# Pre-layer-norm block on one core: maxima five units ahead, a new order of the gate and up loads and splits, the last output projection in four banks, the layer-norm transposes inside the down products

### What does this kernel compute?

```python
def _L0_attn_ref(x, Wq, bq, Bq, Aq, ...):            # x: 4 x 512 x 512, f32
    q, k, v = [_split(lora_linear(x, W, b, B, A))]     # 16 heads of 32, LoRA of rank 16
    attn = softmax(einsum('bhqd,bhkd->bhqk', q, k) * SCALE)
    return lora_linear(merge(einsum('bhqk,bhkd->bhqd', attn, v)), Wo, bo, Bo, Ao)

def _L0_ffn_ref(x, w_gate, w_up, w_down):            # 512 -> 2048 -> 512
    h = silu(x @ w_gate) * (x @ w_up)
    h_sparse = _sparsify_2to4(h)                       # the 2 largest of each 4 neighbours by size
    return h_sparse @ w_down

x = x + _L0_attn_ref(_layernorm(x), ...)
x = x + _L0_ffn_ref(_layernorm(x), ...)
```

### What was edited?

`AHEAD` goes from 4 to 5; the transpose of the maxima and the row's DMA come one unit sooner. The four `gu_raw` loads follow each other at the start of step 13, ahead of the stores of x2, and two of the four roundings (and the VectorE subtractions) move into step 14. The last output projection writes tiles 2 and 3 to the banks `ps_o` and `ps_x` (the new `project_o_tail`) and no longer to the two projection banks a second time. TensorE does both gate halves of (1, 2) and (1, 3), then both up halves; ScalarE takes the silus of step 1 ahead of the rounding of step 0's h. The second layer norm's transposes for steps 2 and 3 stand between the first two and the last two tiles of the down product.

```diff
-AHEAD = 4
+AHEAD = 5
...
-    for t in range(TT):
-        use(("o", TT * LAST + t), t % 2)
+    for t in range(2):
+        use(("o", TT * LAST + t), t)
...
@@ sync
+                if n == GROUPS * LAST + 1:
+                    for j in range(1, J):
+                        load_gu(0, j)
...
-                    if b == LAST:
-                        for j in range(1, J):
-                            load_gu(0, j)
                     load_x_in(b + 2)
...
-                bank, before = PJ["o", NT - 1]
-                sp.wait_ge(pj_ready[bank], before + 1)
+                sp.wait_ge(o_tail_ready[1], 1)
@@ tensor
+            def project_o_tail(t):
+
+                if t == 2:
+                    pe.wait_ge(o_evac, NG)
+                else:
+                    pe.wait_ge(recip_done, 4 * NG)
+                at = slice(t * P, (t + 1) * P)
+                for g in range(GROUPS):
+                    mm = three((ps_o, ps_x)[t - 2][:], oT_hi[:, g, at], oT_lo[:, g, at], w_hi[3][:, g, :],
+                               w_lo[3][:, g, :], g == 0, g == GROUPS - 1)
+                mm.then_inc(o_tail_ready[t - 2], 1)
...
-                project(("k", 2), i)
+                if i < KT:
+                    project(("k", 2), i)
...
-                    if u == UNITS - 3 and n + 1 < NG:
+                    if u == UNITS - 4 and n + 1 < NG:
                         transpose_max(n + 1)
...
                     if q < 2 and t >= 2:
-                        pe.wait_ge(ln_done, TT * (BATCHES + q + 3))
+
+                        pe.wait_ge(ln_done, TT * (BATCHES + q + 2) + t + 1)
...
-            for t in range(TT):
+            for t in range(2):
                 if t < 2:
                     pe.wait_ge(silu_done, 3 + t)
                 for g in range(GROUPS):
                     project_o(("o", TT * LAST + t), g)
+            for t in range(2, TT):
+                project_o_tail(t)
+            for part in range(2):
+                for j in range(2, J):
+                    gate_or_up(1, j, part)
             for q in range(1, STEPS):
-                c = q % BATCHES
-                for j in range(2 if q == 1 else 0, J):
-                    gate_up(q, j)
+                if q > 1:
+                    for j in range(J):
+                        gate_up(q, j)
                 if q in (1, 2):
+                    down(q - 1, range(2))
                     transpose_ln2(q + 1)
-                if q == 2:
-                    pe.wait_ge(ln_done, TT * 2 * BATCHES)
-                down(q - 1)
+                    down(q - 1, range(2, TT))
+                else:
+                    down(q - 1)
@@ scalar
-                    if u == UNITS - 2 and n + 1 < NG:
+                    if u == UNITS - 3 and n + 1 < NG:
                         max_row(n + 1)
...
                     if n == GROUPS * LAST + 1:
-                        if u in (4, 9, 10, 11):
-                            gu_hi_part(0, (4, 9, 10, 11).index(u))
+                        if u in (4, 11):
+                            gu_hi_part(0, u // 8)
...
                     if n == GROUPS * LAST + 2:
+                        if u in (1, 6):
+                            gu_hi_part(0, 2 + u // 6)
...
-                if q:
+                if q > 1:
                     gate(q, 0)
                     gate(q, 1)
...
-                    wait_ready(act, ("o", NT - 2))
-                    wait_ready(act, ("o", NT - 1))
+                    gate(1, 0)
+                    gate(1, 1)
+
+                    for t in range(2):
+                        wait_ready(act, ("o", TT * LAST + t))
+                        act.wait_ge(o_tail_ready[t], 1)
@@ vector
+                if b == LAST and t >= 2:
+                    dve.wait_ge(o_tail_ready[t - 2], 1)
+                    nc.vector.tensor_tensor(dst, (ps_o, ps_x)[t - 2][:], x_res[:, t % 2, :], ALU.add)\
+                        .then_inc(o_tail_free[t - 2], 1)
...
-                        if u in (11, 14):
-                            gu_lo_part(0, 2 + (u - 11) // 3)
+                        if u in (2, 11):
+                            gu_lo_part(0, 2 + u // 11)
...
             product(1, 0)
+            product(1, 1)
             add_o(LAST, 2)
-            product(1, 1)
             add_o(LAST, 3)
```

More of the change, by code:

```diff
@@ L189, in block_kernel @@
         sum_ready, recip_done = sem("sum_ready"), sem("recip_done")
+        o_tail_ready, o_tail_free = [[sem(f"o_tail_{what}{t}") for t in range(2)] for what in ("ready", "free")]
         o_evac, o_norm = sem("o_evac"), sem("o_norm")
@@ L580, in _, with gate_or_up, gate_up @@
                         sums(n - 1)
-                    if u == UNITS - 3 and n + 1 < NG:
+                    if u == UNITS - 4 and n + 1 < NG:
                         transpose_max(n + 1)
-            def gate_up(q, j):
+            def gate_or_up(q, j, part):
                 at = J * q + j
                 s, c = divmod(q, BATCHES)
[L588 to L597, removed]
-                    else:
[L599 to L602, removed]
+                if part == 0:
+                    pe.wait_ge(gu_lo_done[j], s + 1)
+                    if s == 0 and j == 0:
+                        pe.wait_ge(ln_done, TT * (BATCHES + c + 1))
+                if at < J + 2:
+                    if j == 0:
+                        pe.wait_ge(exp_done, UNITS * NG - 1 + part)
+                    else:
+                        pe.wait_ge(silu_done, part + 1)
+                else:
+                    pe.wait_ge((silu_done, h_ready)[part], at - 1)
+                for k in range(KT):
+                    mm = half_of_gate_up((ps_gate, ps_up)[part][j % 2], j, part, c, k)
+                mm.then_inc((gate_ready, up_ready)[part], 1)
+            def gate_up(q, j):
+                gate_or_up(q, j, 0)
+                gate_or_up(q, j, 1)
             def transpose_ln2(c):
                 for t in range(TT):
[L606 to L609, removed]
+                    if c == 2 and t < 2:
+                        pe.wait_ge(o_tail_free[t], 1)
                     if c == LAST and t < 2:
@@ L614, in transpose_ln2, with down @@
                     transpose_x(BATCHES + c, t, ps_ln2[t % 2])
-            def down(q):
+            def down(q, tiles=range(TT)):
                 s, c = divmod(q, BATCHES)
-                pe.wait_ge(dn_lo_done, s + 1)
-                for t in range(TT):
+                for t in tiles:
+                    pe.wait_ge(dn_lo_done, s + 1)
                     split = q + 1 + (t if q == STEPS - 1 else 0)
@@ L623, in down @@
                     if q == 0 and t < 2:
-                        wait_free(pe, ("o", TT * LAST + 2 + t))
+                        wait_free(pe, ("o", TT * LAST + t))
                     if q < 2 and t >= 2:
-                        pe.wait_ge(ln_done, TT * (BATCHES + q + 3))
+                        pe.wait_ge(ln_done, TT * (BATCHES + q + 2) + t + 1)
                     if q:
@@ L913, in _ @@
                     gate(q, 3)
-                if q in (1, 2):
-                    for t in range(TT):
-                        ln_hi(BATCHES + q + 1, t, ps_ln2[t % 2], xn2T_hi[q + 1])
                 size(q, 2)
@@ L923, in _ @@
                     gu_hi_part(s + 1, 3)
+                if q in (1, 2):
+                    for t in range(TT):
+                        ln_hi(BATCHES + q + 1, t, ps_ln2[t % 2], xn2T_hi[q + 1])
                 if q:
@@ L1014, in add_o @@
                 key = ("o", TT * b + t)
-                src = wait_ready(dve, key)
                 dve.wait_ge(x_res_ready, TT * b + t + 1)
                 dst = y[LAST][:, t, :] if b == LAST else x_res[:, t % 2, :]
-                freed(nc.vector.tensor_tensor(dst, src[:], x_res[:, t % 2, :], ALU.add), key)
+                if b == LAST and t >= 2:
+                    dve.wait_ge(o_tail_ready[t - 2], 1)
+                    nc.vector.tensor_tensor(dst, (ps_o, ps_x)[t - 2][:], x_res[:, t % 2, :], ALU.add)\
+                        .then_inc(o_tail_free[t - 2], 1)
+                else:
+                    src = wait_ready(dve, key)
+                    freed(nc.vector.tensor_tensor(dst, src[:], x_res[:, t % 2, :], ALU.add), key)
             def gu_lo_part(s, j):
```

### What does the profiler show before the change?

One profiled execution on the slowest core, in us unless ns is written; L12 is line 12 of the kernel. 1 busy time (PEld: TensorE's weight loads), 2 busy tenths in 40 slices (PEclk: granted clock), 3 DMA queues, 4 the chain that ended last, 5 costly groups with the idle time before them and its releaser, 6 DMA issues.

```text
span 1036.7 us, 11993 instructions
## 1 busy us (share of the span) xinstructions
PE 977.8 (94%) x4400; PEld 707.4 (68%) x4400; DVE 659.8 (64%) x947; ACT 357.7 (35%) x573; POOL 309.2 (30%) x239
## 2 busy tenths in 40 slices
PE   4998999999999999699889999999999999999997
PEld 2675466555565665355568788888888888888886
DVE  4478787778787878575657555664456644666435
ACT  2235455545554555345322232211322213222120
POOL 4226566766676667667110000000000000000000
PEclk9999999999999999799989999999999999999999
DMA  6353223253334324420120120100201002010112
GB/s 223 77 148 102 62 62 83 72 140 75 74 80 125 82 68 101 146 82 1 41 101 1 41 82 1 41 1 1 82 1 41 0 1 82 1 41 1 41 41 81
DMA packets 27288, 65.39 MB, mean 63 GB/s; under 512 B 4768, under 2 KB 5024, under 8 KB 25440
## 3 DMA queue, kind: packets, MB, share of 16 engines
q1 hardware_dynamic: 26592, 64.25, 21.7%
q10 hardware_dynamic: 640, 0.39, 0.1%
HBM read 31.99 MB, written 7.34 MB: 38 GB/s over the span
## 4 chain that ended last, share of the span: by engine, by line
PE 87%; DVE 4%; DMA 4%; issue 2%; ACT 1%; ACTq 0%; SPq 0%; DVEq 0%
PE bank L348 23%; PE bank L349 22%; PE bank L350 21%; PE bank L484 6%; PE bank L451 6%; PE bank L464 5%; DMA stack<-row_max 3%; PE bank L434 2%; PE bank L497 2%; PE bank L440 2%; DVE neg_max L975 1%; DMA lora_raw<-lora_in 1%; DMA gu_raw<-w_gu_in 1%; DVE recip L999 0%; DVE xnT_lo L961 0%
## 5 line engine op out<-in xcount | busy, mean ns | idle before, releaser
L975 DVE TENSOR_REDUCE neg_max<-bank 128x1 f32<-128x512 f32 x256 | 172.1, 676 | 97.8 <-PE bank L464 97.7
L828 ACT ACTIVATE probs<-bank 128x512 f32<-128x512 f32 x256 | 152.7, 598 | 196.9 <-PE bank L451 191.8
L713 POOL TENSOR_TENSOR p_sum<-p_sum,probs 128x512 f32<-128x512 f32 x128 | 174.6, 1386 | 25.0 <-ACT probs L828 24.2
L348 PE MATMUL bank<-xn2T_hi,gu_hi 128*128 128x512 f32 x384 | 150.3, 391 | 2.6 <-ACT silu L883 2.6
L349 PE MATMUL bank<-xn2T_lo,gu_hi 128*128 128x512 f32 x384 | 150.1, 391 | 0.0
L350 PE MATMUL bank<-xn2T_hi,gu_lo 128*128 128x512 f32 x384 | 150.0, 391 | 0.0
L1126 DVE TENSOR_TENSOR h<-bank,silu 128x512 f32<-128x512 f32 x60 | 41.4, 689 | 163.9 <-PE bank L350 163.7
L713 POOL TENSOR_TENSOR p_sum<-probs 128x512 f32<-128x512 f32 x64 | 83.5, 1325 | 138.6 <-ACT probs L828 138.6
L451 PE MATMUL bank<-stack 97*128 97x512 f32 x256 | 108.3, 423 | 17.2 <-DMA stack<-row_max 10.9
L883 ACT ACTIVATE silu<-bank 128x512 f32<-128x512 f32 x64 | 38.1, 598 | 193.6 <-PE bank L350 193.6
L464 PE MATMUL bank<-stack 96*128 96x512 f32 x256 | 103.6, 406 | 1.2 <-DVE neg_max L975 1.2
(11 more groups left out here) (109 smaller groups left out, 1583.6 us busy)
## 6 DMA issues: line engine op xcount, KB each, us to landing
stack<-qk_parts SPq DMA_DIRECT2D x192, 128.0 KB, 2.3
gu_raw<-w_gu_in SPq DMA_DIRECT2D x16, 512.0 KB, 3.5
x_in<-x_in SPq DMA_DIRECT2D x8, 512.0 KB, 4.6
x_res<-x_in SPq DMA_DIRECT2D x16, 256.0 KB, 3.0
dn_raw<-w_down_in SPq DMA_DIRECT2D x4, 1024.0 KB, 4.8
x_dram<-x_res SPq DMA_DIRECT2D x12, 256.0 KB, 2.0
x_in<-x_dram SPq DMA_DIRECT2D x6, 512.0 KB, 4.8
y<-x_dram SPq DMA_DIRECT2D x3, 1024.0 KB, 4.9
```

Source lines behind the costliest of these rows:

```text
L348: nc.tensor.matmul(dst, a_hi, b_hi, start=first, stop=False)
L713: nc.gpsimd.tensor_tensor(p_sum[:, j, :], a, probs[:, kt % 2, j, :], ALU.add)\
L828: nc.scalar.activation(probs[:, kt % 2, j, :], ps_s[u % 2][:], ACT.Exp, scale=SCALE)\
L975: nc.vector.tensor_reduce(neg_max[:, n % 2, i:i + 1], ps_m[i % 2][:], AX.X, ALU.max, negate=True)\
```

### How long did it take before?

| | before |
|---|---|
| median of three, us | 1042.09 (1036.9 to 1043.99) |
| profiled execution, its own time, us | 1038.54 |
| its span, us | 1036.7 |
| TensorE busy | 977.8 us, 94% |
| VectorE busy | 659.8 us, 64% |
| ScalarE busy | 357.7 us, 35% |
| GpSimd busy | 309.2 us, 30% |
| mean granted clock | 0.982 |

### Did it help?

Run time went down by 2.8%.

The time is 1009.52 us (1009.15 to 1010.9, four runs) against 1040.6 us (1036.9 to 1043.99, four runs) for the kernel before: ratio 0.9715, 95% interval 0.9686 to 0.9743. The forecast was 1012 us, 1002 to 1023.

What follows compares the result with a forecast made beforehand. TensorE, busy for 94% of the span, was taken to bound the kernel. Savings of 8.5 + 10.7 + 7.8 + 2.6 - 2 = 27.6 us, plus perhaps 2, took 1042 to 1012 us, 1002 to 1023 in 8 of 10 cases.

Steps and rivals of the forecast that it cites:

- The row of maxima: TensorE's 15 waits for the row, 10.9 us: sending its DMA one unit sooner saves 8.5 us, some returning as VectorE waits.
- Step 13: Loads sooner and roundings later remove TensorE's 6.2 us wait for an exponential and 4.5 us of half clock, together 10.7.
- The hand-over: Last output projection to feed-forward: 7.8 us from four banks and clock, 2.6 from the silu wait, less 2 given back.
- the give-back: Down product's third tile waits behind the transposes for their rounding and subtraction: 1 us in each of two places, 2 us lost.
- The smaller waits around step 14: Smaller waits of TensorE around step 14 go too, adding perhaps 2 us to the saving.
- The way to end slower that was named: Roundings and subtraction delay step 14, masks of steps 1 and 2 start late, clock falls: about 1054 us; chance 0.02.

Runs made afterwards that it cites:

- the five experiments: Hand-over alone 1029.19 us, row and maxima alone 1030.66, loads and splits alone 1033.4, four banks alone 1029.58, each in before; after with x_in loads held back 1005.92.

### Why was the prediction right, and which steps of it missed?

The main cause of the 31.1 us (1040.6 to 1009.52): TensorE, busy for 94% of the span, lost three groups of waits, and with two of them stretches at the lower clock. In the traces TensorE's idle time fell from 58.9 to 38.0 us and its busy time, with the same 4400 matmuls, from 977.8 to 971.1 us. Each part alone in the kernel before took off 11.4 us (the hand-over to the feed-forward layer), 10.0 us (the maxima and their row one unit sooner) and 7.2 us (the loads and splits of the first up and gate weights). The three sum to 28.6 us beside 31.1 us measured for the whole; each of the three intervals is about 3.5 us wide to either side, so nothing says that they do more together than apart.

**The row of maxima, forecast 8.5 us: right.** In each of the 16 steps of the attention (a batch and four heads) the first score matmul needs a row of 8 KB that a DMA brings, and TensorE waited for it 15 times. The prediction said that a row sent one unit (a sixteenth of a step) sooner takes these waits away, and that a few come back. Alone it gave 10.0 us, with the row's waits down from 10.9 us in 15 to 2.6 us in 3. With the whole change the steps up to 13 are 6.6 us ahead in the traces, although step 2 lost 2.1 us.

**Step 13, forecast 10.7 us: mis-sized, as it left out a wait that the change brings.** In step 13 the first up and gate weights are loaded and rounded. The prediction said that with earlier loads TensorE's wait of 6.2 us for an exponential goes, and with it the half clock behind. The wait did go, but step 13 became only 7.1 us shorter (38.64 to 31.54), and this part alone gave 7.2 us. Even of the 7.1 us some 2 may not be due to the loads: in three kernels that left them as they were, step 13 took 36.3 to 36.7 us.

What stood in place of the old wait is one of 5.8 us for the row of maxima of step 14, with granted clock 0.50 from 424 to 430 us. Before, ScalarE stood 7.28 us for a weight, TensorE ran at half clock behind that, and the row went out 11.2 us behind two loads of x_in (512 KB each, 7.9 us to landing) on SyncE's queue, when these had landed. Now ScalarE does not stand. The loads of x_in go out 1.2 us sooner in the step and the row 10.7 us sooner, which is 1.7 us behind them; a DMA of 8 KB that takes 1.8 us in most steps took 6.4 us and landed when x_in had. Holding the loads of x_in back until the row was there brought 1.8 us again, cut that wait to 1.2 us, step 13 to 26.6 us and the time from 1009.52 to 1005.92 us. Step 13 was then 12.1 us shorter than before, so the row's wait is enough to explain what was missing from the 10.7 us. (The term itself was a little small: it took 12 us of half clock behind the old wait, and the trace has some 15, by an estimate 1.4 us more.) The prediction had counted the DMA only as what ScalarE waits for, and had not asked what else would be on the queues when the row went out.

The Trainium skill's page "DMA: Bandwidth & Descriptors", section "Queues, rings and completion order", says that SyncE and ScalarE each have a row of rings on the same 16 DMA engines, and that a completion increment lands only after every earlier write of the same DMA engine, over all its queues. The trace agrees as far as it goes: the row, on ScalarE's queue, was held up by loads on SyncE's (6.4 us for 1.8). The same section has the engines take turns between queues by the packet; no run here tells whether the row's data or only its completion was late.

**The hand-over, forecast 7.8 + 2.6 - 2 = 8.4 us: right in kind, 3 us too small.** Between attention and feed-forward layer stands the last output projection. The prediction said that four banks take away the wait of 6.1 us for a bank, and its clock; that the silu ahead of the rounding of h takes 2.6 us more; and that the transposes inside the down product give back 2 us. The whole hand-over part alone gave 11.4 us. Four banks alone gave 8.9 us between the medians and 7.8 us in the trace. The silu and the new order gave 3.7 us more, by the traces of the whole change and of the four banks, or 2.1 by that of the hand-over part alone. The two shortfalls are the give-back and the clock. Behind each of the two groups of transposes TensorE did wait about 1 us, but the kernel before had a wait of 1.4 us there already: from 1.4 to 1.9 us it is 0.5 us lost and not 2. And a stretch at the lower clock behind the silu's wait, which ended at 530.03 us, was not in the sum (length, busy of PE, PEld, DVE, ACT, POOL, PEclk, DMA share, GB/s, before the change):

```profile
530.00:536.00 6.00, 5.97 (x19) 4.79 (x20) 5.87 (x8) 2.13 (x4) 0.00 (x0) 0.72 0.66 280
```

That is 5.97 us busy at a granted clock of 0.72, an estimated 1.7 us more than at 1.00; after the change the clock is 1.00 through the hand-over.

**The smaller waits around step 14, forecast 2 us: right in size.** Step 14 is 2.3 us shorter. A wait of 1.7 us for the low part of a weight (`gu_lo`) is gone from it. It went with the loads and splits alone too, but there step 14 took 26.67 us, as before (26.83), with granted clock 0.72 and 0.79 in its last 7 us; so the 2.3 us rest on one trace.

The hit of the total, 1012 against 1009.52 us, thus owes something to luck: two misses cancel, 3.5 us too much for step 13 and 3 us too little for the hand-over. It also started from 1042 us, where the kernel before came out at 1040.6. The way to end slower that was named, roundings that delay step 14 and masks that start late, did not show: step 14 got shorter, and the silu's waits fell from 3.2 to 0.5 us.

On the clock the Trainium skill's page "TensorE: Matmul & The Clock Gate", Part 1, says that a gate lets through all pulses of 2.4 GHz or half of them, by what TensorE did before. The trace agrees: behind the wait of step 13 the matmuls start 0.43 us apart at granted clock 0.50, and 0.23 us apart at 1.00.

### What carries over to other kernels?

When a wait on the bounding engine is removed, list every transfer whose time of issue moves with it, on every queue, and look whether a small transfer with a waiting reader now goes out just behind a large one: 8 KB sent 1.7 us behind 1 MB on another queue took 6.4 us for 1.8. Here it was the small one that moved, 10.7 us sooner, as its sender no longer stood. A program in order can hold the big one back by one wait on the small one's semaphore, if nobody needs it soon. And price a stall of the bounding engine with the stretch at the lower clock behind it: here 6 us of idle time brought up to 15 us of half clock before the change (TensorE stayed partly idle in it) and about 4 us after.

### What was not expected of the hardware?

The clock also fell around step 2, without a long wait of TensorE ahead of it: from 104 to 120 us none is over 1.0 us in either trace. Between the sums of steps 2 and 3 the kernel before took 27.05 us in its profiled execution (116.78 to 143.83), after 29.15, and the five experiments 28.6 to 30.1, with granted clock below 1 in one to four windows of 6 us between 110 and 134 us. In the kernel before TensorE was busy for 4.42 of 6 us from 110 to 116 us, and then, busy throughout, at a clock of 0.72:

```profile
116.00:122.00 6.00, 6.00 (x24) 1.84 (x23) 3.34 (x6) 1.71 (x3) 1.27 (x1) 0.72 0.75 172
122.00:128.00 6.00, 5.10 (x21) 1.98 (x20) 5.24 (x9) 3.32 (x6) 3.65 (x3) 1.00 0.39 91
```

After the change it was busy for 5.02 us from 110 to 116 us, and the clock stayed low for longer:

```profile
116.00:122.00 6.00, 5.44 (x18) 1.75 (x16) 3.95 (x6) 2.80 (x5) 1.81 (x2) 0.72 0.90 206
122.00:128.00 6.00, 5.64 (x15) 1.79 (x15) 5.10 (x8) 2.23 (x4) 4.43 (x4) 0.56 0.06 15
```

What brings this drop is not shown, and whether it costs 2.1 us more after the change in every execution is not known either. That the spans are 27.6 us apart and the medians 31.1 has another reason: the profiled execution of before, 1038.54 us, was 2.1 us faster than its median, and that of after, 1010.9 us, 1.4 us slower.
